# A DLRM tower on one core: super blocks written out, narrower grams, and a last block whose layers run tile by tile

## The edit

The loop on each engine is written out, with constants for every wait. Each gram takes 123 stationary columns and 104 moving ones, in place of 128 and 108; the drains, `grams` and the transposes follow, and what is no longer written is zeroed once. In the last superblock the z part of layer 1 is one fp32 product (the two halves of its weights are added back into a free slot of `features`), layers 1 and 2 run tile by tile in banks of their own, layer 3 too, and the last tile's grams are drained by ScalarE (even groups) and VectorE (odd groups). The last tile's grams stand in one run.

```diff
     QG = QUADS // GP
-    assert QG * 4 * F <= 512
+    GW, GC = [FP, FP, FP, F], F - 1
+    assert QG * 4 * GC <= 512
     assert sorted(ONEHOT + SLOTS) == list(range(F)) and all(tables[f].shape[0] == ROWS for f in ONEHOT)
+
+        spare = slots_flat[[x for x in range(RING) if x not in (slot((SUPER - 1) % RING, 0), slot((SUPER - 1) % RING, 1))][0]]
+        w1z = spare[0:ZK, 0:ZC * N1].rearrange("p (c n) -> p c n", c=ZC)
+        zT = spare[0:ZK, ZC * N1:ZC * (N1 + SB)].rearrange("p (t c n) -> p t c n", t=2, c=ZC)
+        tile_h1p = [lookp, [mlpp[:, 0, :], mlpp[:, 1, :]]]
+        tile_h2p = [fillp[0][:, 0:N2], fillp[1][:, 0:N2]]
 
         ids_loaded = sem("ids_loaded")
         gather_ids_loaded = sem("gather_ids_loaded")
...
                     if t == 0 and s < SUPER - 1:
                         spread_ids(s + 1)
-            sp.wait_ge(y_ready, SUPER)
+            sp.wait_ge(y_ready, SUPER + 1)
             sp.dma_start(out.rearrange("(p t) o -> p (t o)", t=TILES), y[:, :]).then_inc(out_stored, 16)
             sp.wait_ge(out_stored, 16)
 
...
@@ -393,15 +411,18 @@
             def gram(s, phase, t, groups):
                 for g in groups:
 
-                    if g >= 2:
+                    if g >= 2 and s * 2 + t == TILES - 1:
+                        pe.wait_ge((gram_drained, gram_drained_dve)[g % 2], (1 - g % 2) * (s * 2 + t) * GP + g // 2)
+                    elif g >= 2:
                         pe.wait_ge(gram_drained, (s * 2 + t) * GP + g - 1)
-                    elif g == 0 and not (isinstance(s, int) and s == 0 and t == 0):
+                    elif g == 0 and s + t > 0:
                         pe.wait_ge(gram_drained, (s * 2 + t) * GP)
                     for q in range(QG):
                         at = 4 * (g * QG + q)
                         quad = features[:, slot(phase, t), at:at + 4, :]
-                        last = pe.matmul(gramp[g % 2][:, q * 4 * F:(q + 1) * 4 * F],
-                                         quad.rearrange("d j f -> d (j f)"), quad[:, :, 0:F], start=True, stop=True)
+                        last = pe.matmul(gramp[g % 2][0:sum(GW), q * 4 * GC:(q + 1) * 4 * GC],
+                                         quad.rearrange("d j f -> d (j f)")[:, 0:sum(GW)], quad[:, :, 0:GC],
+                                         start=True, stop=True)
                     last.then_inc(gram_filled, 1)
 
 
                     last.then_inc(h2_filled, 1)
 
+            def tile_dense(phase, t):
+                for n in range(N1 // P):
+                    pe.matmul(tile_unit(t, n), w1d[:, n * P:(n + 1) * P], denseT[:, phase, t * P:(t + 1) * P],
+                              start=(n % 2 == 0), stop=False, skip_group_check=True)
+
+            def tile_layer1(t, half):
+                pe.wait_ge(w1z_joined, 1)
+                pe.wait_ge(zT_ready, t + 1)
+                for n in (2 * half, 2 * half + 1):
+                    for c in range(ZC):
+                        last = pe.matmul(tile_unit(t, n), w1z[:, c, n * P:(n + 1) * P], zT[:, t, c, :],
+                                         start=False, stop=(c == ZC - 1), skip_group_check=True)
+                last.then_inc(tile_h1_filled, 1)
+
+            def tile_layer2(t):
+                for c in range(N1 // P):
+                    pe.wait_ge(tile_h1_ready, t * 2 + c // 2 + 1)
+                    last = pe.matmul(tile_h2p[t], h1[:, c, t * P:(t + 1) * P], w2_sb[:, c, :],
+                                     start=(c == 0), stop=(c == N1 // P - 1))
+                last.then_inc(tile_h2_filled, 1)
...
                     layer2(s - 1, 1, 0)
-                    gram(s, phase, 0, (6, 7))
+                    gram(s, phase, 0, (6,))
+                    layer2(s - 1, 1, 1)
+                    gram(s, phase, 0, (7,))
                     for g in range(4):
                         rows_fill(s, 1, g)
-                    layer2(s - 1, 1, 1)
                     z_fill(s, 0)
+                    tile_dense(phase, 0)
                     rows_fill(s, 1, 4)
                     rows_fill(s, 1, 5)
+                    tile_layer1(0, 0)
+                    features_ready(s, 1)
+                    gram(s, phase, 1, range(GP))
                     next_layer1(s - 1)
-                    features_ready(s, 1)
-                    gram(s, phase, 1, (0, 1, 2))
-                    layer1_dense(phase, 0)
-                    gram(s, phase, 1, (3, 4))
-                    pe.wait_ge(zT_lo_ready, s * 2 + 1)
-                    layer1_dense(phase, 1)
-                    gram(s, phase, 1, (5, 6, 7))
+                    tile_dense(phase, 1)
+                    tile_layer1(0, 1)
+                    tile_layer2(0)
                     z_fill(s, 1)
-                    pe.wait_ge(zT_lo_ready, s * 2 + 2)
-                    for n in range(N1 // P):
-                        layer1(n)
-                    for t in range(2):
-                        for half in range(2):
-                            layer2(s, t, half)
+                    tile_layer1(1, 0)
+                    tile_layer1(1, 1)
+                    tile_layer2(1)
                     return
                 gram_beside_lookups(s, phase, 0)
                 rows_fill(s, 1, 0)
@@ -544,10 +584,8 @@
             pe.wait_ge(w1z_hi_ready, 1)
             pe.wait_ge(w1z_lo_ready, 1)
             pe.wait_ge(weights_loaded, WEIGHTS)
-            with pe.Fori(0, (SUPER - 2) // RING) as i:
-                for n in range(1, RING + 1):
-                    superblock(i * RING + n, n % RING)
-            superblock(SUPER - 1, (SUPER - 1) % RING)
+            for s in range(1, SUPER):
+                superblock(s, s % RING)
 
 
         @block.scalar
...
                 act.wait_ge(gram_filled, s * (2 * GP) + GP * t + g + 1)
+                if s + t + g == 0:
+                    act.wait_ge(grams_zeroed, 1)
                 for j in range(4):
-                    src = gramp[g % 2][32 * j:32 * j + 32, 0:QG * 4 * F].rearrange("f (q c) -> f c q", q=QG)
-                    last = copy(grams[32 * j:32 * j + 32, :, g * QG:(g + 1) * QG], src[:, j * F:(j + 1) * F])
+                    at = slice(FP * j, FP * j + GW[j])
+                    src = gramp[g % 2][at, 0:QG * 4 * GC].rearrange("f (q c) -> f c q", q=QG)
+                    last = copy(grams[at, 0:GC, g * QG:(g + 1) * QG], src[:, j * GC:(j + 1) * GC])
                 last.then_inc(gram_drained, 1)
 
             def drain_ids(it, g):
 
+            def copy_z(s, t):
+                act.wait_ge(z_filled, s * 2 + t + 1)
+                copy(zT[:, t], zp[t].rearrange("k (c n) -> k c n", c=ZC)).then_inc(zT_ready, 1)
+
+            def tile_relu1(t, half):
+                act.wait_ge(tile_h1_filled, t * 2 + half + 1)
+                for n in (2 * half, 2 * half + 1):
+                    last = act.activation(h1[:, n, t * P:(t + 1) * P], tile_unit(t, n),
+                                          ACT.Relu, bias=b1_sb[:, n:n + 1])
+                last.then_inc(tile_h1_ready, 1)
+
             def relu1(u, half):
                 act.wait_ge(h1_filled, u * 2 + half + 1)
...
                     drain_rows(s, phase, 1, g)
                 if not ahead:
-                    high_z(s, 0)
+                    copy_z(s, 0)
                 drain_rows(s, phase, 1, 4)
                 drain_rows(s, phase, 1, 5)
                 if ahead:
@@ -654,7 +706,12 @@
                     drain_grams(s, 1, range(6, GP))
                     drain_lookup(s + 1, after, 3)
                 else:
-                    drain_grams(s, 1, range(GP))
+                    tile_relu1(0, 0)
+                    drain_grams(s, 1, range(0, GP, 2))
+                    tile_relu1(0, 1)
+                    copy_z(s, 1)
+                    tile_relu1(1, 0)
+                    tile_relu1(1, 1)
 
             act.wait_ge(rows_numbered, 1)
             act.wait_ge(ids_transposed, 1)
@@ -679,13 +736,8 @@
             act.wait_ge(lo_ready, NO)
             superblock(0, 0)
             act.wait_ge(w1z_lo_ready, 1)
-            with act.Fori(0, (SUPER - 2) // RING) as i:
-                for n in range(1, RING + 1):
-                    superblock(i * RING + n, n % RING)
-            superblock(SUPER - 1, (SUPER - 1) % RING)
-            high_z(SUPER - 1, 1)
-            relu1(SUPER - 1, 0)
-            relu1(SUPER - 1, 1)
+            for s in range(1, SUPER):
+                superblock(s, s % RING)
 
 
         @block.vector
...
 
-                dve.wait_ge(gram_drained, (s * 2 + t + 1) * GP)
-
-                if not (isinstance(s, int) and s == 0 and t == 0):
+                last_tile = s * 2 + t == TILES - 1
+                dve.wait_ge(gram_drained, (s * 2 + t + 1) * GP - last_tile * GP // 2)
+                if last_tile:
+                    dve.wait_ge(gram_drained_dve, GP // 2)
+
+                if s + t > 0:
                     dve.wait_ge(z_packed, s * 2 + t)
-                dve.transpose(gramsT[:, :, :].rearrange("p g f -> p (g f)"),
```

(81 more changed lines are left out.)

## The computation

```python
e = stack([tbl_f[ids[:, f]] for f in range(26)], axis=1)
combined = concatenate([e, dense_x[:, None, :]], axis=1)      # 2048 x 27 x 128
interact = einsum('bfd,bgd->bfg', combined, combined)
z = interact[:, I, J]                                          # the 351 pairs above the diagonal
h = concatenate([z, dense_x], axis=1)                          # 2048 x 479
h = maximum(h @ W_top1 + b_top1, 0)                            # 512 units
h = maximum(h @ W_top2 + b_top2, 0)                            # 256 units
y = h @ W_top3                                                 # 2048 x 1
```

## Baseline

| what | value |
|---|---|
| time, median of 3 runs (lowest to highest) | 418.45 us (416.6 to 419.08) |
| the profiled execution's own time | 415.22 us |
| its span | 413.2 us |
| TensorE busy | 369.9 us (90%) |
| ScalarE busy | 242.8 us (59%) |
| VectorE busy | 202.6 us (49%) |
| GpSimd busy | 283.6 us (69%) |
| GpSimd idle between gathers, put down to "issue" | 87.5 us, at most 0.3 us at a time |
| chain of waits, share on TensorE | 75% |

### Its profile

The page is one execution under the profiler, slowest core; times in us unless marked ns, Lnnn a source line. Parts: engine busy times, 40 slices in busy tenths (PEclk is TensorE's granted clock), DMA queues, the critical chain, the costliest instruction groups (busy, mean ns, idle before and its releaser), DMA issues.

```text
span 413.2 us, 8357 instructions
## 1 busy us (share of the span) xinstructions
PE 369.9 (90%) x2890; PEld 349.0 (84%) x2890; DVE 202.6 (49%) x761; ACT 242.8 (59%) x721; POOL 283.6 (69%) x295
## 2 busy tenths in 40 slices
PE   0778687999999999999997999999999999998856
PEld 0567687989898999989896999989898999997745
DVE  2897674274454664274443664373455565202121
ACT  1554466556667566655665566656665565658631
POOL 5787777777777777777777777777777777772000
PEclk9999998999999999999999999999999999999969
DMA  7993522422233212422243222422132222120000
GB/s 164 246 260 70 148 59 52 107 60 54 55 75 87 58 52 53 107 60 54 56 83 84 57 52 53 107 62 56 52 92 75 51 52 59 52 58 21 0 1 2
DMA packets 18258, 30.43 MB, mean 74 GB/s; under 512 B 8245, under 2 KB 11253, under 8 KB 18215
## 3 DMA queue, kind: packets, MB, share of 16 engines
q0 software_dynamic: 9216, 18.89, 19.8%
q1 hardware_dynamic: 8999, 10.97, 9.7%
HBM read 29.80 MB, written 0.04 MB: 72 GB/s over the span
## 4 chain that ended last, share of the span: by engine, by line
PE 75%; ACT 9%; DVE 7%; issue 5%; DMA 2%; SPq 1%; ACTq 0%; DVEq 0%
PE gramp L403 27%; PE lookp L358 26%; PE mlpp L425 9%; ACT features L556 5%; PE mlpp L436 5%; PE fillp L379 5%; DVE onehot L714 4%; PE mlpp L419 2%; DVE table_lo L796 2%; DMA ids_all<-ids_dram 2%; ACT gram_sb L556 1%; ACT zT_hi L556 1%; PE mlpp L385 1%; DMA features<-in_ids 1%; SPq L245 1%
## 5 line engine op out<-in xcount | busy, mean ns | idle before, releaser
L308 POOL DMA_INDIRECT rows<-in_tbl,gather_ids x288 | 282.9, 982 | 90.1 <-issue 87.5
L556 ACT ACTIVATE gram_sb<-gramp 32x108 f32<-32x108 f32 x512 | 128.8, 252 | 79.3 <-PE gramp L403 74.0
L714 DVE TENSOR_SCALAR onehot<-ids_all 125x256 fp32r<-125x256 f16 x512 | 129.0, 314 | 48.5 <-PE lookp L358 44.3
L403 PE MATMUL gramp<-features 128*128 128x108 f32 x1024 | 131.4, 275 | 2.8 <-DVE h L752 1.3
L403 PEld LDWEIGHTS gramp<-features 128*128 128x128 f32 x1024 | 125.0, 193 | 4.2 <-DVE h L752 1.6
L358 PE MATMUL lookp<-onehot,table_hi 125*128 125x256 f32 x512 | 79.2, 296 | 5.5 <-DVE onehot L714 5.4
L358 PE MATMUL lookp<-onehot,table_lo 125*128 125x256 f32 x512 | 75.6, 291 | 0.0
L358 PEld LDWEIGHTS lookp<-onehot,table_hi 125*128 125x128 f32 x512 | 66.3, 191 | 8.3 <-DVE onehot L714 8.1
L358 PEld LDWEIGHTS lookp<-onehot,table_lo 125*128 125x128 f32 x512 | 66.1, 192 | 0.0
L556 ACT ACTIVATE features<-fillp 128x512 f32<-128x512 f32 (+2 forms) x96 | 54.0, 611 | 16.0 <-PE fillp L379 15.9
L379 PE MATMUL fillp<-ident,rows 128*128 128x128 f32 x304 | 46.1, 280 | 15.3 <-ACT features L556 13.5
(11 more groups left out here) (48 smaller groups left out, 167.1 us busy)
## 6 DMA issues: line engine op xcount, KB each, us to landing
rows<-in_tbl,gather_ids POOLq DMA_INDIRECT x288
ids_all<-ids_dram SPq DMA_DIRECT2D x7, 500.0 KB
features<-in_tbl SPq DMA_DIRECT2D x4, 448.0 KB
rows<-in_r_dense_x SPq DMA_DIRECT2D x16, 64.0 KB, 6.3
rows<-in_tbl SPq DMA_DIRECT2D x2, 448.0 KB
w_sb<-in_W_top SPq DMA_DIRECT2D x1, 512.0 KB
h<-in_tbl SPq DMA_DIRECT2D x1, 448.0 KB
gram_sb<-in_tbl SPq DMA_DIRECT2D x1, 448.0 KB
```

Source lines behind the costliest of these rows:

```text
L308: pool.indirect_dma_start(rows[:, t, SLOTS.index(f), :], None, tables[f], bass.IndirectOffsetOnAxis(ap=gather_ids[:, s * 2 + t, f:f + 1], ...
L403: last = pe.matmul(gramp[g % 2][:, q * 4 * F:(q + 1) * 4 * F], quad.rearrange("d j f -> d (j f)"), quad[:, :, 0:F], start=True, stop=True)
L556: return act.activation(o, i, ACT.Copy)
L714: last = dve.tensor_scalar(onehot[:, k % HOTS, c, :], ids_all[0:RP, g, j, :], float(c), None, ALU.is_equal)
```

## Timing with the edit

Change in run time: -3.2%.

The kernel takes 404.31 us (median of 4 runs, 401.94 to 406.83) against 417.86 us before (4 runs): a ratio of 0.968, 95% interval 0.960 to 0.976. The profiled execution took 402.5 us; its span is 400.6 us, 12.6 us less than before.

The account below looks back on a forecast made before the run. TensorE, busy 90% of the span, was taken to set the time; 5.5 us up to the last tile's grams plus 9 behind gave 14.5, less a little for clock: 418.45 to 404.5 us, range 400 to 410.

Parts of the forecast that it names:

- The loop edge: Where the loop turns back, the issue gap is 2.38 us against 0.82 inside; written out, about 1.6 us go.
- Stationary columns set the gram's pace: Gram passes are limited by 128 stationary columns; with 123, eight take about 0.845 us, saving 4.2 us over 120 groups.
- The gathers as a cap: GpSimd's last gather ends at 374.60 us, so the last tile's grams start at about 379 us, 5.5 us gained.
- the wait that moves off: TensorE's 1.33 us wait for VectorE ahead of the last tile's grams, claimed to move off.
- tile products: Products claimed to come in ahead of the last tile's grams, at 2.2 us.
- The last stretch: Last tile's grams to the store's issue: about 17.8 us claimed instead of 26.8, 9 saved.
- Turning and packing: Step behind the last tile's grams, put at 2.1 us.
- VectorE as second drain: Last tile's grams with two drains, claimed to take 8.5 us instead of 11.3.
- A little for a lowered clock behind the idle stretch: Unsized deduction from the summed 14.5 us saving, for a lowered clock behind the idle stretch.

## Review

### Why the prediction was right, and where it missed

The change made the kernel faster by 13.5 us by the medians, 12.6 us between the two profiled spans; 404.5 us was forecast and 404.31 measured. The main cause is the last superblock: TensorE does less work behind the last tile's grams, at full clock, and the stretch from the start of these grams to the store falls from 26.8 to 19.45 us, for 0.68 us more ahead of it. Behind them layer 1 is 24 passes in 2.91 us in place of 36 in 5.94, and what follows it takes 2.88 us in place of 5.34, for one tile and not two. With the old last superblock put back into the changed kernel, the stretch from the last superblock's first grams to the end takes 6.0 us more. The narrower grams bring 3.26 us in superblocks 1 to 6, about 4 in all by the same rate, and the written-out loop 2.1.

**The loop edge, 1.6 us forecast: right, a little small.** The kernel before with the loop alone written out took 273.70 us for superblocks 1 to 6, against 275.80: 2.1 us, of which nearly all in the one superblock that held the turn (47.50 to 45.62 us).

**Stationary columns set the gram's pace, 4.2 us forecast: right in mechanism and size.** The reading was that a pass takes 110 ns with 108 moving columns and with 128, so the 128 stationary ones must count. With 128 stationary columns put back, six superblocks take 273.68 us; with 108 moving columns put back instead, 270.45; with neither, 270.42. That is 3.26 us for 96 groups of eight passes, 34 ns a group. Over the 120 groups ahead of the last tile's grams it comes to 4.1 us.
In the Trainium skill, "TensorE: Matmul & The Clock Gate", section "LDWEIGHTS (loading the stationary operand)", the load of the stationary operand is said to go by its columns, their number over 1.2 in ns; an estimate from that figure is 107 ns for 128 columns and 102.5 for 123. The traces agree in what counts and nearly in the size: from pass to pass 110 and 105.5 ns.

**The gathers as a cap, so that the last tile's grams start at 379 us: the number fits, the reason was wrong.** The grams started at 379.32 us. But the last rows were transposed from 377.54 us on without a wait for them. The terms of the prediction itself need no cap: 5.8 us from loop and grams, 1.33 for the wait that moves off, less 2.2 of tile products is 4.9, a start at 379.6 us. Measured, 5.91 us at the first tile's grams shrank to 5.23: 2.23 us of tile products (0.89 and 1.34) came in ahead, less the 1.33 us wait for VectorE that left and some 0.2 us of narrower grams. Of the 5.91, 0.53 lies in the start of the kernel, which differs more than that from one execution to the next. TensorE's wait in this stage, 1.32 us at 375.03, is for ScalarE, which first has the last gram group to drain.
The gathers are near all the same. With 108 moving columns put back, in an execution that came to this place 1 us sooner, TensorE waited there until 376.47 us, 2.7 us after the last gather was issued. At that rate the rows of the changed kernel, whose last gather was issued at 372.98 us, were there at about 375.7, some 1.6 us (an estimate) before TensorE loaded them at 377.27.

**The last stretch, 17.8 us forecast for 26.8: mis-sized, 19.45 measured.** So 7.35 us were saved and not 9. Two terms were too small. The grams were put at 8.5 us and took 9.77: the four rounds over the two banks, 379.32 to 387.87, are 8.55 us, and the prediction has no term for the drain of the last group behind them, 1.22 us. Turning and packing were put at 2.1 us; that is what VectorE took, but the transposes of z began 2.89 us after the turning began, since they stand behind layer 2 of the tile before in TensorE's program, which ran until 391.98 us. That order costs 0.8 us. From the transposes to layer 1 it took 1.00 us, less than the 1.5 forecast; layer 1 (2.91, forecast 2.7) and the rest (2.88, forecast 3) fit.

**VectorE as second drain, counted in the 8.5 us: nothing.** With ScalarE draining all groups the same stretch takes 9.73 us in place of 9.77, and the kernel 404.67 us in place of 404.31. Two banks tie each filling to the drain before it: a bank is filled (1.12 us), drained (1.04) and handed over twice (0.06 together) in 2.22 us, and in that time one engine drains two groups just as well, at 2.19 us. As for what did take the stretch from 11.26 to 9.77 us: with 128 stationary columns put back it takes 9.95, so 0.18 us is the narrower grams. The rest is most likely the two batches of dense products, 0.88 us each, that no longer stand between the groups; no run puts them back alone.

**"A little for a lowered clock behind the idle stretch": the other way round.** The clock was a cost of the kernel before, which the change removed. Before, TensorE idled 3.3 us ahead of the z transposes; the granted clock was 0.50 between 398 and 401 us, and the three transposes took 0.91 us and layer 1 5.94. In the changed kernel the first tile's layers fill that time, the clock stays at 1.00, and the transposes take 0.34 us. Filling the gap of the old last superblock with 28 useless transposes showed the price: the clock stayed at 1.00, the transposes of z took 0.56 us in place of 0.92 and layer 1 4.52 in place of 5.79, and from the last tile's grams to the end of layer 3 26.36 us became 24.74. So about 1.6 us of the 7.35 are clock, and not fewer passes; of the fall from 0.91 to 0.34 us 0.22 is that the transposes no longer start behind a wait.

The last stretch fell short by 1.6 us and the part ahead of it by 0.3. The sum of 14.5 us, and 14 in the time that was forecast, stands against 12.6 in the spans and 13.5 in the medians. That the time was met to 0.2 us is luck: the runs of the changed kernel alone spread over 4.9 us, and the sum was 1.9 us above what the stretches gave.

### What to carry to other kernels

Ask which operand sets the pace of a short matmul before trimming either: here 4% fewer stationary columns gave 4%, and 4% fewer moving ones gave nothing. Before you put a second engine on a drain, count one buffer's whole round: with two banks it brought nothing here. And independent work placed in a wait near the end can pay twice: it leaves the tail itself, and here it kept TensorE's clock up for what came behind (1.6 us), while work queued in front of the critical transposes must end before their operand is ready, or it delays them (0.8 us here).

### What the runs showed of the hardware

TensorE ended its last gram pass of the kernel before at 394.71 us and stood idle until 398.00. Busy times and, behind them, the granted clock:

```profile
core 0: us, PE busy (x) PEld busy (x) DVE busy (x) ACT busy (x) POOL busy (x), PEclk, DMA share, GB/s
395.00:398.00 3.00, 0.00 (x1) 0.00 (x1) 2.10 (x10) 0.75 (x3) 0.00 (x0) 0.76 0.01 3
398.00:401.00 3.00, 1.83 (x7) 1.43 (x8) 0.56 (x1) 0.49 (x1) 0.00 (x0) 0.50 0.00 0
```

So the clock fell from 1.00 to 0.50 (2.4 to 1.2 GHz) while the engine was idle. The passes of layer 1 started 0.21 us apart from 400.07 to 403.4 us and 0.12 apart after that, when it had come back. What this costs differs by execution: in the kernel with the loop alone written out, after the same 3.3 us of idle, the granted clock was still 1.00 up to 398 us, 0.60 from 398 to 401 and 0.50 from 401 to 404, and layer 1 of the last superblock took 7.21 us where the kernel before had 5.94, for the same 36 passes. In the Trainium skill, "TensorE: Matmul & The Clock Gate", section "What's actually happening", the array is throttled by default and activity releases it; the two levels in these traces agree.

The same happens at another place, and moves whole runs. In the first superblock TensorE has a thin stretch from 60 to 68 us; it idles 2.68 us there in each of the next two kernels. Busy time and granted clock of two stretches, in the kernel after:

```profile
64.00:68.00 4.00, 2.63 (x17) 1.88 (x18) 1.50 (x4) 3.33 (x8) 3.08 (x4) 1.00 0.17 49
68.00:72.00 4.00, 4.00 (x38) 4.00 (x38) 2.23 (x9) 2.53 (x11) 3.08 (x4) 1.00 0.22 53
```

In the kernel with the loop alone written out, whose TensorE there has the same work but for the wider grams:

```profile
64.00:68.00 4.00, 3.14 (x14) 2.68 (x14) 1.31 (x3) 2.37 (x6) 3.25 (x3) 0.51 0.19 49
68.00:72.00 4.00, 3.85 (x23) 3.51 (x21) 2.29 (x9) 2.18 (x9) 2.95 (x4) 0.63 0.19 49
```

Up to the end of the first layer 1 the eight traces took between 90.96 and 95.25 us, and the four highest, 93.35 to 95.25, have the lowest granted clock here: 0.57 to 0.63 on average from 64 to 72 us, against 0.79 and more in the others. Against that, six superblocks repeated within 0.04 us between kernels with the same gram and loop. That is why medians of two kernels 2 us apart say little here and stretches of their traces say much.
